# A two-layer macaron block on Trainium2: ScalarE's function tables loaded by hand in three sets, and all five instruction orders laid out anew

**Trace summary.** How to read it: one execution, slowest core, us unless ns; L and a number is a source line. 1 busy time by engine, 2 the same in 40 slices (tenths; PEclk the granted TensorE clock), 3 DMA queues, 4 the chain that set the end, 5 groups by cost and what they waited for, 6 DMA issues and landing times.

```text
span 280.9 us, 4654 instructions; the slowest of 8 cores (273.8 to 280.9 us)
## 1 busy us (share of the span) xinstructions
PE 242.8 (86%) x1463; PEld 195.6 (70%) x1463; DVE 179.4 (64%) x474; ACT 159.7 (57%) x324; POOL 138.0 (49%) x124
## 2 busy tenths in 40 slices
PE   8899999916609954989989999999899999999995
PEld 6788887803305422855746999988788898879994
DVE  1476349267998789779996627354497454875331
ACT  3467466996669852686844644461934467434450
POOL 2008564879733695119740264563317606470562
PEclk9979999986985699599999999999999999999999
DMA  3964811272533242123000000000000000000001
GB/s 67 304 141 138 236 47 37 63 265 86 144 85 113 93 122 85 46 75 122 29 1 2 0 2 0 0 2 1 2 0 1 2 0 4 1 0 2 0 4 37
DMA packets 9513, 16.58 MB, mean 59 GB/s; under 512 B 1288, under 2 KB 2832, under 8 KB 9360
## 3 DMA queue, kind: packets, MB, share of 16 engines
q1 hardware_dynamic: 9488, 16.27, 19.4%
HBM read 15.94 MB, written 0.33 MB: 58 GB/s over the span
## 4 chain that ended last, share of the span: by engine, by line
PE 53%; DVE 15%; ACT 12%; issue 10%; POOL 4%; DMA 4%; SPq 1%; DVEq 0%; ACTq 0%; POOLq 0%
PE y L767 14%; PE flow L681 9%; PE flow L682 8%; PE flow L683 8%; DVE decay L1163 6%; PE misc L741 3%; DMA x<-x_dram 3%; PE m_c L816 3%; ACT decay L990 2%; DVE scan L1170 2%; POOL val L1250 2%; ACT xn L883 1%; PE m_c L697 1%; PE misc L798 1%; DMA bc_sb<-bc_dram 1%
## 5 line engine op out<-in xcount | busy, mean ns | idle before, releaser
L1250 POOL TENSOR_TENSOR val<-val,spread_w 128x512 f32<-128x512 f32 x56 | 71.7, 1290 | 78.3 <-ACT spread_w L905 51.0
L681 PE MATMUL flow<-xt_hi,w_hi 128*128 128x256 f32 x240 | 77.1, 321 | 0.7 <-ACT val L913 0.5
L682 PE MATMUL flow<-xt_lo,w_hi 128*128 128x256 f32 x240 | 68.4, 285 | 0.0
L683 PE MATMUL flow<-xt_hi,w_lo 128*128 128x256 f32 x240 | 68.2, 284 | 0.0
L767 PE MATMUL y<-val,w_down 128*128 128x256 f32 x240 | 61.0, 383 | 0.8 <-POOL val L1250 0.6
L1099 DVE TENSOR_TENSOR val<-val,flow 128x512 f32<-128x512 f32 x56 | 38.0, 685 | 31.7 <-PE flow L683 20.6
L681 PEld LDWEIGHTS flow<-xt_hi,w_hi 128*128 128x128 f32 x240 | 46.3, 193 | 5.0 <-DVE xt_lo L1040 1.4
L767 PEld LDWEIGHTS y<-val,w_down 128*128 128x128 f32 x240 | 42.0, 190 | 8.2 <-POOL val L1250 2.2
L913 ACT ACTIVATE val<-flow 128x512 f32<-128x512 f32 x60 | 34.9, 597 | 21.6 <-PE flow L683 14.0
L682 PEld LDWEIGHTS flow<-xt_lo,w_hi 128*128 128x128 f32 x240 | 46.4, 193 | 0.6 <-issue 0.2
L1259 POOL TENSOR_TENSOR scan<-dtu,bc_sb 128x512 f32<-128x512 f32 x32 | 40.0, 1270 | 13.4 <-PE m_c L816 9.7
(11 more groups left out here) (152 smaller groups left out, 306.6 us busy)
## 6 DMA issues: line engine op xcount, KB each, us to landing
bc_sb<-bc_dram SPq DMA_DIRECT2D x32, 256.0 KB, 3.2
stage<-split_dram SPq DMA_DIRECT2D x15, 256.0 KB, 4.6
w_down<-down_dram SPq DMA_DIRECT2D x1, 1152.0 KB, 7.8
w_down<-down_dram SPq DMA_DIRECT2D x1, 768.0 KB, 9.3
sel<-sel_dram SPq DMA_DIRECT2D x1, 288.0 KB, 8.4
stage<-split_dram SPq DMA_DIRECT2D x1, 264.0 KB, 5.6
proj<-proj_dram SPq DMA_DIRECT2D x1, 257.5 KB, 3.8
x<-x_dram SPq DMA_DIRECT2D x2, 128.0 KB, 5.1
```

The costliest lines, as they stand in the source:

```text
L681: nc.tensor.matmul(out, w[0], xs[0], start=True, stop=False)
L682: nc.tensor.matmul(out, w[0], xs[1], start=False, stop=False)
L683: return nc.tensor.matmul(out, w[1], xs[0], start=False, stop=True)
L1250: tt(v, v, spread_of(s), ALU.mult).then_inc(cb_pool, 1)
```

**Old kernel.**

| | us |
|---|---|
| median of 3 runs | 279.28 |
| the runs | 278.89 to 282.09 |
| span of the profiled execution, slowest core (7) | 280.9 |
| spans of the other seven cores | 273.8 to 275.8 |

**Reference program.**

```python
x = x + 0.5 * moe0(ln(x))      # 8 experts, top 2, hidden 192
x = x + mamba(ln(x))           # inner 256, 16 states, 4 taps
x = x + 0.5 * moe0(ln(x))
x = x + 0.5 * moe1(ln(x))      # 8 experts, top 2, hidden 256, one shared expert
x = x + fourier_attn(ln(x))    # unit spectra, cumulative sum over time
x = x + 0.5 * moe1(ln(x))
```

**Change tried.** Four edits. PLAN has new numbers for nearly every step: the same steps on the same engines, 20 warm and 7 late steps as before, one late step now in the middle of span 1's scans and one in call 6. ScalarE loads its tables by hand, from three sets: one for Silu and Tanh, one for Exp and Ln, one for Sqrt; TABLE_OF names the set of a step, and a load is issued where a step's set isn't the last loaded. Copy, Identity, Abs, Relu and Square name none, but m_dt (Abs, Relu) is listed with the second set. A load by hand takes the place of all loads by the compiler. The steps are sorted by TensorE's number before they are counted, and the count of POOL's weighings (cb) is made by their own order.

```diff
 PLAN = {
-    "prep0": (3, 25, 6, 8, 11, 12, 15, 24, 36, 29, 43, 51, 53),
...
-    "mamba0": (124, 130, 133, 136, 138, 141, 143, 145, 148, 151, 155, 157, 160, 172, 183, 175, 180, 186, 191,
-        193, 203, 209, 204, 222),
...
-    "setup": (170, 500, 506, 508, 515, 518),
-    "warm": (0, 1, 2, 4, 7, 9, 13, 14, 16, 18, 20, 33, 39, 49, 63, 121, 140, 182, 206, 207),
...
-    "late_warm": (689, 690, 691, 692, 693, 698, 699),
+        "prep0": (3, 29, 6, 8, 9, 11, 13, 20, 38, 35, 44, 51, 53),
...
+        "mamba0": (126, 132, 135, 137, 144, 147, 149, 152, 156, 158, 159, 163, 167, 171, 180, 173,
+        176, 181, 185, 190, 191, 196, 209, 214),
...
+        "setup": (107, 488, 500, 501, 511, 517),
+        "warm": (0, 1, 2, 4, 7, 10, 12, 15, 17, 22, 23, 26, 28, 43, 150, 205, 212, 213, 216, 218),
+        "late_warm": (392, 680, 684, 689, 694, 700, 832),
...
+GATE_TABLE, SCAN_TABLE, ROOT_TABLE = "silu_and_others", "natural_log_exp_and_others", "sqrt_and_others"
+TABLE_OF = {"uh": GATE_TABLE, "rt_a": GATE_TABLE, "m_u": GATE_TABLE, "m_z": GATE_TABLE,
+            "m_sp": SCAN_TABLE, "m_exp": SCAN_TABLE, "m_dt": SCAN_TABLE,
+            "a_mag": ROOT_TABLE}
...
-    steps.sort(key=lambda s: min(s.at.values()))
+    steps.sort(key=lambda s: s.at.get("pe", min(s.at.values())))
...
+    for s in sorted((s for s in steps if s.kind == "cb"), key=lambda s: min(s.at.values())):
+        s.by_pool = weighs_on_pool(s.b)
+        cbs[s.by_pool] += 1
+        scaled[s.b] = s.by_pool, cbs[s.by_pool]
...
         @block.scalar
         def _(act):
+            loaded = [None]
+
+            def table(name):
+
+                if loaded[0] != name:
+                    nc.scalar.preload_act_table_set(name)
+                    loaded[0] = name
+
+            table(GATE_TABLE)
             for s in steps["act"]:
                 k = s.kind
+                if k in TABLE_OF:
+                    table(TABLE_OF[k])
```

More of the change, by code:

```diff
@@ L66 @@
 PLAN = {
[29 rows of a table removed]
-    "split": (22, 10, 19, 35, 17, 31, 37, 26, 34, 60, 47, 55, 71, 64, 67, 86, 77, 82, 95, 84, 88, 117, 103,
-        114, 149, 142, 146, 178, 144, 173, 201, 174, 185, 254, 184, 205, 210, 217, 216, 225,
-        242, 268, 292, 294),
-    "setup": (170, 500, 506, 508, 515, 518),
-    "warm": (0, 1, 2, 4, 7, 9, 13, 14, 16, 18, 20, 33, 39, 49, 63, 121, 140, 182, 206, 207),
-    "spread": (56, 59, 62, 66, 70, 73, 79, 81, 91, 94, 96, 98, 109, 112, 126, 128, 152, 154, 156, 159, 161,
[6 rows of a table removed]
-    "pairs": (23, 41, 27, 48, 61, 74, 40, 45, 52, 58, 68, 87, 46, 54, 57, 69, 76, 92, 65, 75, 72, 78, 85, 100,
[21 rows of a table removed]
-    "late_warm": (689, 690, 691, 692, 693, 698, 699),
[29 rows of a table added]
+        "split": (18, 14, 16, 24, 19, 21, 36, 27, 32, 61, 49, 58, 67, 55, 60, 78, 62, 72, 121, 68,
+        114, 127, 93, 98, 198, 101, 113, 200, 119, 125, 231, 153, 177, 260, 208, 222, 243, 256, 255,
+        270, 262, 276, 292, 295),
+        "setup": (107, 488, 500, 501, 511, 517),
+        "warm": (0, 1, 2, 4, 7, 10, 12, 15, 17, 22, 23, 26, 28, 43, 150, 205, 212, 213, 216, 218),
+        "late_warm": (392, 680, 684, 689, 694, 700, 832),
+        "spread": (56, 59, 64, 70, 75, 77, 81, 85, 88, 91, 94, 99, 108, 111, 112, 116, 128, 131,
[6 rows of a table added]
+        "pairs": (30, 41, 48, 54, 63, 76, 34, 45, 52, 65, 74, 92, 39, 47, 57, 69, 84, 95, 66, 73,
[20 rows of a table added]
 }
@@ L387, in number @@
             prep_of[s.call] = s.no
-        if kind == "cb":
-            s.by_pool = weighs_on_pool(s.b)
-            cbs[s.by_pool] += 1
-            scaled[s.b] = s.by_pool, cbs[s.by_pool]
         if kind in ("down", "ye"):
```

**Outcome.** The kernel now needs 3.2% less time.

The changed kernel takes 270.88 us (median of 4, 270.24 to 271.97), against 279.86 (median of 4, 278.89 to 282.09) for the kernel before, timed beside it: a ratio of 0.968, interval 0.9615 to 0.9746. Every ratio here is to the kernel before on the same chip, over the executions in the faster of two states alone (three of seven for the transfer of B in halves, most or all elsewhere). Forecast were 269.2 us and a range of 264.8 to 276.3.

> The changed kernel once more, as the yardstick for the others of this chip. Both theories: 0.968 of the kernel before, first scan ending at 53 to 55 us, 17 table loads.

What follows compares the result with a forecast made beforehand. Limits: one chain to the first scan in the head, VectorE in the middle, TensorE in the tail. Head -4.5, middle -5.6, tail -0.6 and allowance +0.6 sum to -10.1 us: 269.2 us off the median, range 264.8 to 276.3.

Steps and rivals of the forecast that it cites:

- The earlier start: Head: ug of call 0's last pair 1.4 us earlier, 0.8 given back between yt and m_in: -0.6 us.
- The allowance for chunk 10: Chunk 10's split now right before m_in, its load issued later; might hold the chain: +0.6 us, bounds 0 and +1.5.
- Term (1): Middle: the 2.58 us hole before the third scan gets filled by VectorE's moved work: -2.6 us.
- term (2): Middle: earlier m_add of states 6 and 7 removes the wait before scan 13; scan 15's 1.31 goes too: -2.4 us.
- Term (3): Middle: VectorE instructions such as shift, stretched beside POOL's, cost less: -0.5 us, bounds 0 and -1.5.
- Term (4): Middle: four up products delay span 1's scan 6 at half clock, m_z's extra loads stay hidden: +1.1 us.
- term (5): End of the middle: last scan and its product now stand inside the latency of call 3's norm: -1.2 us.
- B: Rival, the port: VectorE's moved instructions collide with POOL's, yt and head up to 1.3 us later: 270.5 us, chance 0.06.
- A: Rival: VectorE's filled holes in the middle are replaced by new ones, only the head's gain stays: 274.8 us, chance 0.22.
- D: Rival: thinner filler lets TensorE's clock fall in the tail, slower than before; 32 us at half clock give 285.2; chance 0.05.
- E: Rival: table loads don't come out as counted; softplus keeps its 2.6 us, state 15 its 1.3: 273.1 us, chance 0.05.
- C: Rival, better than summed: no half-clock stretch before scan 6, Term (4) unpaid, allowance unused: 266.6 us, chance 0.10.

Runs made afterwards that it cites:

- tables alone: The kernel before, in its old order, with only the hand-written table loads added: 278.08 us, ratio 0.9885 to the kernel before.
- order alone: The changed kernel's new order without the hand-written loads, so the compiler places them: 277.82 us, ratio 0.9939 to the kernel before.

**Why the prediction came out as it did.**

The forecast was 1.7 us low, against a change of 9.0. The loads and waits that it named did go, and they carry the gain; three steps failed, though (what comes late next in the head, the sign of the port's term, the tail), and the head's sum came out by luck. Of its signs, the 17 loads, the waits ahead of scans 2, 13 and 15, the middle's idle time (5.2 us) and the tail's clock came as said; the first scan began at 51.9 on the slowest core, core 0, and not at 54.7. By its own steps:

*Head, -4.5.* The first scan came 4.6 earlier, but not by those terms. Softplus gave 2.7 (forecast 2.6), the place of m_u 1.6 (1.6). The two gate products cost nothing (0.3), as m_dt's product starts 2.6 behind m_u in both kernels; the load ahead of Abs, taken as free, cost 0.1. The earlier start gave 1.5 by m_in instead of 0.6: mis-sized, since yt came 1.9 earlier where I had 1.4, and of the 0.8 that I gave back between yt and m_in 0.4 was paid. With rounding that makes 5.8 at dtu. The step that failed is what is late next: I named the third load and let the rest of the gain pass to the first scan. The transfer of B and C was next, and took 1.2 back (1.9 in the second profile). The two errors cancel, which is luck. It was to be seen in the trace of before: core 4's first drive already waited for the transfer at 56.85, and over the eight cores it landed at 54.9 (median), 0.6 ahead of dtu. The chain of m_in to the first scan has two arms behind m_xp, one through softplus and one through DRAM, and I priced only the one that ended last. The allowance for chunk 10 was not needed.

*Middle.* Term (1) came as said: no core waits ahead of the third scan. Of the 2.4 of term (2) some 2.0 came (0.3 remain ahead of scan 13); that the sums' place is what did it holds only in part, as undoing it brings the waits back on half of the cores. The runs with one half of the change tell the holes apart (medians): ahead of the third scan 1.2 is left with tables alone and 0 with order alone, ahead of scan 13 it is 0.9 and 0.3, ahead of scan 15 0 and 1.0. So the order closed the first two, and the tables the third, as the prediction had it. From the first scan to the last product it is 5.1 less on the median core (3.9 in the second profile), where terms (1) to (4) make 4.4. Term (3), the port, had the wrong sign: what instructions of VectorE in the middle took beyond the usual duration of their kind, counted where that is over 0.1 us, adds up to 0.5 to 1.5 us on the cores before (median 1.1) and 0.4 to 2.9 after (2.1), so about 1.0 more where I had 0.5 less, and `shift` is still held for 1.25. Term (4) is confirmed in kind: 0 at full clock, 1.4 or 2.5 at half, where I took 1.1 with bounds of 0 and 2.2; in the profiled executions it falls on the slowest core or close to it. So is its cover for the extra loads. Why the clock falls on some cores and not on others is open.

*Tail and term (5).* Here one term had the wrong size and one the wrong sign. From the last product to the end I had -1.2 and -0.6; it is +0.7. The norm's overlap gives 0.4 (the old tail behind the new front, 128.3 against 128.7), and the new tail costs 1.1 instead of giving 0.6. Fewer filler steps were counted as time won, but these had stood in a wait, and other waits of 0.6 and 1.1 have opened.

*Rivals.* B did not occur: yt of call 0 came 1.9 earlier in spite of the collisions. A's condition (the middle refills) did not, nor D's: the tail's clock is 1.00. E is out by the count of 17. Of C, the half-clock stretch before scan 6 did not go away: one core had it before (6.3 us from scan 5 to scan 6, core 7), one in the first profile after and three in the second; only the unused allowance came of it.

**What to carry to other kernels.**

Loads of tables written by hand are worth as much as the order they stand in: here each alone gave about 1% and both gave 3%, because one brought the operand forward and the other the transfer that is needed beside it, and because the one load that remained was hidden in the new order alone. When a stall on a chain goes, walk every operand of the next instruction back to its source, the ones through DRAM too, and take the largest. And price filler at what it delays, not at how long it runs. Profile the same kernel twice before you read a difference of 1 us between two traces.

**What the runs showed of the hardware.**

Not expected was how the first broadcast from DRAM behaves. From issue to landing it took 4.8 us on the median core, and 5.6 in the second profile of the same kernel; with half its bytes ahead it took 4.5, with no other state's transfer beside it 4.2. Between cores of one execution the drive behind it starts up to 2.2 us apart (50.07 to 52.24). What sets it is open.

The eight cores, with the same program, also disagree on the clock: one core, with TensorE busy 1.30 of 2 us ahead, fell to 1.2 GHz, and another, with 1.36, did not. A middle held at a clock of 0.98 by filler still had the fall at that one place on three cores.

A switch of tables took 1.283 us in all profiles, and the next instruction of ScalarE began as little as 0.01 behind it. The Trainium skill (ScalarE: Activation LUTs, section "What ACT_TABLE_LOAD costs") adds a drain of 1.38 to it. By that the two loads put back into softplus would have cost 5.3 between m_dt and dtu; they cost 2.7, so the measurement decides for the load alone.
